# Two linear layers with residual layer norms on 8 cores: weight casts moved away from stage 1's passes, and statistics half a step later

## The diff under test

It is made of three edits. `PRE` goes from 16 blocks (all odd ones) to 13 (1 to 25), so 26 half blocks are cast early and not 32. The early casts are placed anew: one per step in stage 0's steps 12 to 31 (before, two and one in turn in steps 17 to 31, 23 in all), none in stage 1's steps 4, 8, 12, 16 and 20 (before, one in each), and one per step from step 26 on (six, to step 31; before, four, to step 29). The statistics of stages 0, 1 and 2 at `FIN_A` and `FIN_B` stand behind the second half of the step and not behind the first.

```diff
-PRE = [oc for oc in range(OC) if oc % 2 == 1]
+PRE = list(range(1, 26, 2))
...
         take = 0
-        if s == 0 and ls >= 17:
-            take = 1 + ls % 2
-        elif s == 1 and (ls % 4 == 0 and 4 <= ls <= 20 or ls >= 26):
+        if s == 0 and ls >= 12 or s == 1 and ls >= 26:
             take = 1
...
                     for no in range(len(chunks)):
                         half(i, kh, no)
-                    if kh == 0 and s < 3:
+                    if kh == 1 and s < 3:
                         if ls == FIN_A[s]:
                             stats(s, "x" if s == 0 else "y", BG[s][0])
                         if ls == FIN_B[s]:
```

## The computation

```python
def _layernorm(x, axis=-1, eps=1e-5):
    m = jnp.mean(x, axis=axis, keepdims=True)
    v = jnp.var(x, axis=axis, keepdims=True)
    return (x - m) / jnp.sqrt(v + eps)

# x [4, 4096, 4096], weight [4096, 4096], W_base [4096, 4096],
# W_router [8, 4096], lora_A [8, 16, 4096], lora_B [8, 4096, 16]
attn = lambda x: jnp.einsum('bsi,oi->bso', x, weight) + bias
def ffn(x):
    logits = xf @ W_router.T                       # top-2 of 8 experts, softmax over the two
    h = jnp.einsum('td,erd->ter', xf, lora_A)
    lora_out = jnp.einsum('ter,eor,te->to', h, lora_B, w) * SCALING
    return x @ W_base.T + b_base + lora_out
x = x + _layernorm(attn(_layernorm(x)))
x = x + _layernorm(ffn(_layernorm(x)))
```

## Where the time went without the edit

| | |
|---|---|
| time, 3 runs | median 2032.73 us (2032.44 to 2093.38) |
| the profiled execution's own time | 2038.41 us |
| its span, slowest core (core 1) | 2036.9 us |
| spans of the 8 cores | 1994.3 to 2036.9 us |
| TensorE busy | 1903.8 us (93%) |
| VectorE, ScalarE, GpSimd busy | 1031.0 us, 554.6 us, 190.7 us |
| DMA | 395.72 MB; GpSimd's queue busy 51.9%, SyncE's queue 30.6% of the 16 DMA engines' span |

### Profiler output for the unedited kernel

One profiled execution on the slowest core, in us unless ns is written; L12 is line 12 of the kernel. 1 busy time (PEld: TensorE's weight loads), 2 busy tenths in 40 slices (PEclk: granted clock), 3 DMA queues, 4 the chain that ended last, 5 costly groups with the idle time before them and its releaser, 6 DMA issues.

```text
span 2036.9 us, 26150 instructions; the slowest of 8 cores (1994.3 to 2036.9 us)
## 1 busy us (share of the span) xinstructions
PE 1903.8 (93%) x9288; PEld 864.1 (42%) x9288; DVE 1031.0 (51%) x1521; ACT 554.6 (27%) x783; POOL 190.7 (9%) x365
## 2 busy tenths in 40 slices
PE   6999999999998979988999999999999999999970
PEld 2434444444443334433544444444444444444430
DVE  0674456664444457736235555756326555324348
ACT  3433233231322233322133333333112111112020
POOL 3001111110000000010000000000000001111100
PEclk9999999999998989998999999999999999999985
DMA  9959889999999979995369998898437879838964
GB/s 149 170 91 160 133 139 145 147 144 143 184 217 189 204 158 217 231 201 104 86 166 252 251 257 224 241 264 222 107 117 245 268 253 310 265 114 281 323 234 165
DMA packets 118048, 395.72 MB, mean 194 GB/s; under 512 B 13728, under 2 KB 13728, under 8 KB 117152
## 3 DMA queue, kind: packets, MB, share of 16 engines
q0 software_dynamic: 48656, 192.14, 51.9%
q1 hardware_dynamic: 69264, 201.91, 30.6%
HBM read 405.18 MB, written 126.88 MB: 261 GB/s over the span
## 4 chain that ended last, share of the span: by engine, by line
PE 75%; DMA 15%; DVE 6%; issue 2%; ACT 1%; SPq 0%; POOL 0%; DVEq 0%; ACTq 0%; POOLq 0%
PE P_ L513 67%; DMA zr_<-zd 7%; DMA xr_<-yd 2%; DMA out<-xr_ 2%; PE P_ L407 2%; DMA w_<-wA 1%; DMA U_<-xT 1%; PE psE_ L513 1%; PE P_ L523 1%; DMA yd<-xr_ 1%; DVE xr_ L655 1%; DVE U_ L665 1%; ACT sqb_ L876 1%; PE psM_ L530 1%; DVE U_ L662 1%
## 5 line engine op out<-in xcount | busy, mean ns | idle before, releaser
L513 PE MATMUL P_<-U_,w_ 128*128 128x512 bf16 x7808 | 1721.2, 381 | 18.3 <-ACT sqe_ L866 15.9
L513 PEld LDWEIGHTS P_<-U_,w_ 128*128 128x128 bf16 x7808 | 766.4, 98 | 950.2 <-issue 38.8
L601 DVE TENSOR_TENSOR accS_<-accS_,zst_ 128x512 f32<-128x512 f32 x186 | 128.2, 689 | 365.7 <-ACT sqe_ L866 365.4
L865 ACT ACTIVATE zst_<-P_,bis 128x512 bf16<-128x512 f32 x190 | 129.9, 684 | 452.2 <-PE P_ L513 302.4
L866 ACT ACTIVATE sqe_<-P_,bis 128x512 bf16<-128x512 f32 x254 | 173.0, 681 | 0.0
L920 ACT CAST U_<-xr_ 128x1024 bf16<-128x1024 f32 x64 | 66.9, 1045 | 387.7 <-DVE xr_ L655 387.7
L614 DVE TENSOR_TENSOR accQ_<-accQ_,sqe_ 128x512 f32<-128x512 f32 x248 | 169.5, 684 | 0.0
L959 POOL DMA_DIRECT2D w_<-wA x120 | 64.4, 545 | 881.6 <-PE P_ L513 737.4
L865 ACT ACTIVATE U_<-P_,bis 128x512 bf16<-128x512 f32 x64 | 44.0, 687 | 375.8 <-PE P_ L523 324.1
L650 DVE TENSOR_TENSOR zr_<-zr_,mb_ 128x1024 bf16<-128x1024 bf16 x96 | 66.0, 687 | 158.6 <-DMA zr_<-zd 158.0
L655 DVE TENSOR_TENSOR xr_<-xr_,zr_ 128x1024 f32<-128x1024 f32 x96 | 117.6, 1225 | 17.3 <-DVE zr_ L652 17.3
(11 more groups left out here) (94 smaller groups left out, 620.6 us busy)
## 6 DMA issues: line engine op xcount, KB each, us to landing
w_<-wA POOLq DMA_DIRECT2D x120, 512.0 KB, 11.6
w_<-wsF POOLq DMA_DIRECT2D x66, 544.0 KB, 7.1
w_<-wsF POOLq DMA_DIRECT2D x66, 512.0 KB, 8.0
xr_<-xT SPq DMA_DIRECT2D x64, 512.0 KB, 10.8
yd<-xr_ SPq DMA_DIRECT2D x64, 512.0 KB, 8.8
zd<-zst_ SPq DMA_DIRECT2D x96, 256.0 KB, 11.2
zr_<-zd SPq DMA_DIRECT2D x96, 256.0 KB, 10.7
xr_<-yd SPq DMA_DIRECT2D x48, 512.0 KB, 7.9
```

The source lines that it names most:

```text
L513: m = t.matmul(tgt[:], wt[:, q * 128:(q + 1) * 128], col(U[c], k), start=(k == 0), stop=(k == KT - 1 and kind != "F"))
L601: held(v.tensor_add(tgt, tgt, src))
L865: a.activation(z, bank(n)[:], AF.Identity, bias=b)
```

## Expected

Bound: TensorE waiting at stage 1's statistics for passes delayed by early casts on nearly full DMA engines. Core 5's 2034.7 minus 20.8 (lateness) minus 6.9 (later statistics) gives 2007.0; plus 1.5 minus 5.7 makes 2003 us, range 1986 to 2016.

## Measured

The kernel now needs 1.5% less time.

| | before | after |
|---|---|---|
| executions compared | 2032.4 to 2042.6 us | 1998.8 to 2027.2 us |
| ratio, 95% interval | | 0.9849 [0.9806, 0.9893] |
| profiled execution, own time | 2038.41 us | 2000.32 us |
| spans of the 8 cores | 1994.3 to 2036.9 us | 1985.0 to 1998.8 us |

A forecast was written before the change was run, and what follows sets the result against it.

The forecast's parts named there:

- full and half credit: Stage 1's passes: removed early casts and queue shorten them by their whole DMA time (2003 us) or half of it (2007).
- Step 13: Stage 1's first statistics, where TensorE waits for VectorE's split A: ready at 695.5 us on core 1, so no wait.
- Stage 0's bump: Steps 12 to 17: queue grows 2.4 us a step, weight landing rises from 7.1 to about 21.5 us, TensorE doesn't wait.
- Stage 2's three blocks more and its later statistics: Three more blocks read as float32 and written back, statistics half a step later: cost zero, at most a few us.
- Pass B's first addition: Stage 1, after step 13's statistics: it came 12.4 us behind them before; estimated 3 us less.
- The half-credit rival: Stage 1's passes: two queues share the engines, so a cast delays a pass by half its length; 2007 us, chance 0.20.
- the one of casts that only fill gaps: Early casts cost the passes nothing, only the moved statistics help; 2023 us, chance 0.07.
- Stage 1 then starts with ... some 18 us less in the queue: Stage 0's end: fewer casts shrink GpSimd's queue, weights land in about 7 us, and split A comes 18 us earlier.
- the sum for core 1: Split A at 725.8 minus 12.3 (three casts) minus 18 (queue), 695.5; second statistics 34.6 us earlier, span 1995.4.
- pass B on the slowest core: Core 5 in stage 1: 206.9 us between statistics minus 11.2 makes 195.7, leaving 15.9 us late at step 26; span 2007.0.
- the 8.6 us wait for ScalarE: Core 1's longest wait for ScalarE's evacuations, placed between stage 1's two statistics and expected to go.
- The rival of no lateness: Stage 1: all lateness of the passes goes, on cores 1 and 5; 1987 us (1984 to 1992), chance 0.22.

The follow-up runs named there:

- the forced version: Changed kernel with two early casts a step in stage 0's steps 12 to 17, none in 18 to 23, one from 24; one execution, slowest span 2016.8 us.
- the first group: Follow-up runs on one chip beside the kernel before (2023 us there), with casts or statistics changed singly, casts put back, or the long queue restored.
- the kernel of the first group: Kernel before with only the statistics of stages 0 to 2 moved half a step later; ratio 0.9965 to the kernel before.
- the third group: Follow-up runs on another chip, timed beside the unchanged kernel before, whose seven executions there are cited.
- the kernel with 12 blocks and even outputs: Changed kernel with 12 early-cast blocks, not 13, none in stage 1's steps 26 and 27, stage 3 outputs one group per half step; ratio 0.9763 to before.

## Looking back

### Why the prediction held, and which of its steps did not

The forecast, 2003 us or 0.985 of before, was met: 0.9849, and 1999 to 2000 us in two of the three executions compared; the third, 2027.2 us, lies outside the range of 1986 to 2016. The steps are another matter. The time could not have decided between full and half credit either, as 2007 us, the time of the half, lies in the same range. And two errors cancelled: the slowest span was 1998.8 us and not 2007.0, while the 5.7 us by which the profiled execution stood above the median before were not there after.

*Right.* Lateness of the passes on some cores was the loss, and the casts beside them its largest cause: the casts alone give 0.9912, the statistics alone 0.9965. An early cast was put at 4.1 us of DMA time and costs pass A 5.0 to 5.1. Step 13 lost its wait on every core. Stage 0's bump, forecast at 21.5 us of landing, was 19.6 near 290 us, and its end 7.4 where 7 was forecast; the forced version waited 15 to 19 us for 18 computed. Stage 2's three blocks more and its later statistics made no wait of TensorE on any core. Pass B's first addition came 9.4 us behind the statistics on core 1, 3 us less than before, as estimated. The half-credit rival fell by 15 us against 6, the one of casts that only fill gaps by the run with the casts alone.

*Wrong: "Stage 1 then starts with ... some 18 us less in the queue", and the 18 us taken off split A.* The last casts were issued at about 471 us, pass A's first loads at 516. In those three steps the engines had about 8.3 us of transfers per 13.84, so they worked off 5.5 us a step, some 18 in all. I took a landing time of 450 to 500 us for the work left at 516. The runs of the first group give 2.2 us in its place. What a long queue does cost, and I didn't count, is at the end of stage 0 itself: weights issued from 471 to 485 us landed in 25.8 to 28.4 us against a lead of 27.7, and TensorE waited 2.4 us on core 1 and 4.0 on core 5. All eight cores' first statistics in stage 1 came at 511.2 to 518.3 us before and at 510.8 to 513.1 after. Pass A begins later with them: its first addition came at 528.4 to 537.1 us before, with a median of 534.7, and at 528.0 to 530.3 after, with 529.5. The six cores that had waited 2.4 us or more for weights all began at 534.3 or later, the two with 0.7 us at 528.4 and 531.0. So on this pair some 5 us of the 18 did come, by a later start and not by a queue in the way of pass A.

*Hidden by this error:* on core 1 split A came 39 us earlier, and 12.3 + 18 = 30.3 had been subtracted. In the first group, with the same casts and the same long queue, split A was ready at 697 to 707 and not up to 725, so a good part of those 39 us belongs to that execution. Of the 9 us between the medians (713.2 against 704.1), 6 are pass A's start (534.7 against 528.3), where the kernel of the first group waited 1.2 us at most for weights; no run tells the rest. With the 18 us left out, the sum for core 1 would have put split A at 713.5 us, a wait of 11 us at step 13 and a span of 2006.5, and the time would still have been set by core 5 with 2007.0, whose split A (715.9 - 12.3 = 703.6) was early enough without them. That the number survived is luck.

*Mis-sized: pass B on the slowest core.* From one pair of statistics to the next I gave core 5 195.7 us and the wait at step 26 15.9. It took 181, the unhindered time, and the slowest core, now core 7, took 189 with a wait of 8.1. The term itself fits elsewhere: core 1 took 185.6 for 186.2 forecast, and core 7 went from 199.6 to 188.8. For core 5, either casts cost more there than 8.2 for two, or the neighbours' missing casts helped, or its 206.9 was that execution's and not the kernel's: in seven executions of the kernel before in the third group the slowest was not one core but one of cores 1 to 5. No run here removes the casts on some cores only, so that stays open. The late wait for ScalarE in stage 3 offset part of it: 7.5 us on core 7, where the 4.5 us of core 5 had been carried on. And I named the 8.6 us wait for ScalarE as one between the two statistics. It ended at 627.9 us, inside pass A, and is gone after.

*The rival of no lateness* would have been right about the casts that stayed: with those of steps 26 to 28 gone too, step 26 has no wait on any core. It came too early by those three casts.

### What to carry to other kernels

Where the DMA engines are nearly full, a transfer with slack of its own can delay the one beside it that has none, here by its whole time on the engines and not by half: place it where no deadline follows. Judge a backlog where the next deadline starts, not where the queue is longest: between the two it may drain, and ask what waits at its longest point too. Read more than one execution before a forecast hangs on one core. Sum the transfers of a step against the step, and compare the growing landing time with the lead; that told both the harmless bump and the harmful one to a few us. And when one stage's wait is gone, read what was second: here, spreading 16 outputs over twice the steps gave 0.0042 more within one group, over a quarter of what the change gave.

### What the runs showed of the hardware

With the two queues together near 100% of the 16 DMA engines in pass A (56.9 + 39.8% before), three casts (512 or 544 KB written each) set a ring of loads and stores back by 14.9 and 15.4 us in two pairs of runs, more than the 12.3 us that their share of a full queue gives. Cutting their rows to 1024 and 1088 elements changed little (split A at 696.5 to 708.4 us against 697.3 to 709.4). By the Trainium skill, "DMA: Bandwidth & Descriptors", section on queues, rings and completion order, an engine goes round the queues that have work, a packet at a time. The 6 us of the half credit, which the prediction read out of that rule, are less than half of what was measured.

The kernel before took 2023, 2028 and 2038 us by the median on three chips. Its cores ended up to 42.6 us apart with the same program. Cores without lateness differ by less: the kernel with 12 blocks and even outputs ends within 5.1 us on all eight.
